# A two-layer graph network on one core: VectorE's group and key work set apart in single steps, wider offset loads, and another schedule of sort columns

**Trace summary.** How to read it: one execution, slowest core, us unless ns; L and a number is a source line. 1 busy time by engine, 2 the same in 40 slices (tenths; PEclk the granted TensorE clock), 3 DMA queues, 4 the chain that set the end, 5 groups by cost and what they waited for, 6 DMA issues and landing times.

```text
span 1249.1 us, 22643 instructions
## 1 busy us (share of the span) xinstructions
PE 1014.1 (81%) x5476; PEld 744.9 (60%) x5476; DVE 1011.9 (81%) x3611; ACT 742.1 (59%) x1929; POOL 864.5 (69%) x873
## 2 busy tenths in 40 slices
PE   4589969898989679999999977787777778777775
PEld 3478847776777547777777755565545544433432
DVE  7999979999999887777777659999978876555554
ACT  4799639999899246665656259885678760000000
POOL 1687747777777677777776027777777777777774
PEclk7699969999899879999999989989899997778887
DMA  5011223333333536666666233333333333444443
GB/s 152 2 24 38 39 75 102 102 99 102 102 103 102 158 92 186 199 198 195 186 202 191 99 134 102 104 102 105 106 102 103 103 104 106 119 122 122 122 123 90
DMA packets 81117, 144.17 MB, mean 115 GB/s; under 512 B 17494, under 2 KB 55860, under 8 KB 80996
## 3 DMA queue, kind: packets, MB, share of 16 engines
q0 software_dynamic: 40096, 103.20, 30.2%
q1 hardware_dynamic: 40900, 39.55, 9.5%
HBM read 109.61 MB, written 32.99 MB: 114 GB/s over the span
## 4 chain that ended last, share of the span: by engine, by line
DVE 34%; PE 33%; POOL 10%; issue 10%; DMA 8%; ACT 4%; DVEq 1%; POOLq 0%; SPq 0%; ACTq 0%
PE bank L1253 15%; PE bank L1368 11%; POOL rows L477 10%; DVE x_sb L912 9%; DMA rows<-table,idx 8%; DVE oh_m L897 5%; DVE oh_t L845 5%; ACT oh_f L530 3%; PE bank L1234 3%; DVE oh_p L833 2%; DVE oh_m L900 2%; DVE oh_f L838 2%; DVE pos_acc L720 1%; DVEq L904 1%; DVE mask L685 1%
## 5 line engine op out<-in xcount | busy, mean ns | idle before, releaser
L477 POOL DMA_INDIRECT rows<-table,idx x784 | 767.9, 979 | 313.6 <-issue 209.7
L1253 PE MATMUL bank<-rows,oh_m 128*128 x1808 | 628.8, 443 | 170.0 <-DMA rows<-table,idx 55.6
L1253 PEld LDWEIGHTS bank<-rows,oh_m 128*128 128x128 f32 x1808 | 316.3, 208 | 312.7 <-issue 290.4
L912 DVE TENSOR_TENSOR x_sb<-x_sb,bank 128x256 f32 x904 | 371.9, 411 | 8.4 <-PE bank L1253 6.9
L1234 PE MATMUL bank<-oh_t,oh_f 125*128 125x220 bf16 (+3 forms) x2425 | 320.2, 253 | 13.5 <-ACT oh_f L530 13.0
L530 ACT ACTIVATE oh_f<-oh_p,ew_part 125x128 bf16<-125x128 f16 x800 | 304.8, 692 | 36.3 <-DVE oh_p L833 36.2
L530 ACT ACTIVATE oh_f<-oh_p,hi 125x128 f16<-125x128 f16 x400 | 269.8, 675 | 87.1 <-DVE oh_p L833 87.0
L1234 PEld LDWEIGHTS bank<-oh_t,oh_f 125*128 125x128 f16 (+1 forms) x2425 | 258.5, 119 | 94.7 <-ACT oh_f L530 15.4
L530 ACT ACTIVATE oh_f<-oh_p,lo 125x128 f16<-125x128 f16 x400 | 270.9, 677 | 0.0
L845 DVE TENSOR_SCALAR oh_t<-iota_t,pos_t 125x220 bf16<-125x220 f16 (+3 forms) x725 | 204.0, 301 | 38.4 <-PE bank L1253 37.2
L900 DVE TENSOR_SCALAR oh_m<-iota_p,local 128x128 f32<-128x128 f32 x464 | 144.8, 312 | 76.8 <-PE bank L1253 75.8
(11 more groups left out here) (175 smaller groups left out, 637.1 us busy)
## 6 DMA issues: line engine op xcount, KB each, us to landing
table<-stage SPq DMA_DIRECT2D x100, 256.0 KB, 3.0
rows<-table,idx POOLq DMA_INDIRECT x784, 2.8
table<-stage SPq DMA_DIRECT2D x25, 128.0 KB
x_sb<-in_x_dram SPq DMA_DIRECT2D x1, 3072.0 KB
out_dram<-rows SPq DMA_DIRECT2D x24, 128.0 KB
w_sb<-in_L_gnn_weight_dram SPq DMA_DIRECT2D x2, 1024.0 KB, 7.6
scattered<-pay,place POOLq DMA_INDIRECT x75, 2.6
w_sb<-in_L_gnn_weight_dram SPq DMA_DIRECT2D x1, 256.0 KB, 17.2
```

The lines of the kernel that those rows point to most:

```text
L477: pool.indirect_dma_start(out=ring_rows(s)[:, g % RR, :], out_offset=None, in_=table[:, :], in_offset=bass.IndirectOffsetOnAxis(ap=idx[s % ...
L912: V.tensor_tensor(acc[:, ds(off, D)], acc[:, ds(off, D)], message_bank(s, t), ALU.add).then_inc(s_acc, 1)
L1253: TE.matmul(message_bank(m, t), oh_m[:, (MS[m] + t) % OR, :], rows_flat[m][:, ds(slot, D)], start=True, stop=True).then_inc(s_msg, 1)
```

**Starting point.**

| | before |
|---|---|
| median of 3 runs | 1248.33 us (1246.1 to 1248.78) |
| the profiled execution | 1251.05 us, span 1249.1 us |
| busy: PE, DVE, ACT, POOL | 1014.1, 1011.9, 742.1, 864.5 us |
| gathers of rows (GpSimd) | x784, 979 ns each, 767.9 us |
| sums of messages (VectorE) | x904, 411 ns each, 371.9 us |
| share of the chain that ended last | DVE 34%, PE 33%, POOL 10%, issue 10%, DMA 8%, ACT 4% |

**Task.**

```python
# x [3125, 256] f32; src, dst, edge_type_8 [50000] i32 (edges sorted by dst); edge_weight [50000] f32
h = maximum(layernorm(x), 0)
x = x + segment_sum((h @ W0)[src] * edge_weight[:, None], dst, 3125) + b0       # layer 0
h = maximum(layernorm(x), 0)
xt = einsum('ni,rio->rno', h, W1)                                              # 8 relations
x = x + relu(segment_sum(xt[edge_type_8, dst], src, 3125) + b1)                # layer 1
```

**Change tried.**

`keys` and `positions` are cut into eight pieces each, put into steps of a running phase (or, for the second chunk, columns 64 to 71 of the first sort and steps 0 to 7 of the first phase) where they had stood in one block between phases. The comparison that makes a group's `oh_p` is issued at the start of a step (in the first sort, two columns early), and the products that read it follow at the step's end. One load brings eight block offsets to registers, not four. Many waits of VectorE for its own last instruction move to just ahead of the next reader. The sort columns of the second chunk begin at step 10 of the first phase, and of the third chunk's 110 columns the first 45 lie in the first 30 steps of the second phase. The fields `hi32` and `lo32` lie elsewhere in memory. The pieces of `keys` between the first two and the last, and those of `positions`, are the same instructions as before.

```diff
+    OL = 8
...
+    EARLY, SOON = 30, 45
...
     def at_step(m, c):
 
-        return c * (TS[m] - ENDING) // CCS[m + 1]
+        if m == 1:
+            return c * EARLY // SOON if c < SOON else EARLY + (c - SOON) * (TS[m] - ENDING - EARLY) // (CCS[m + 1] - SOON)
+        begin = 10 if m == 0 else 0
+        return begin + c * (TS[m] - ENDING - begin) // CCS[m + 1]
...
-        first, last = chain(m) + 24, TS[m] - ENDING + 2
+        first, last = chain(m) + 24, TS[m] - ENDING - 8
...
-        hi32, lo32 = ([sb_over(f"ew_part{k}", f"{n}32_{k}", [EP, CC], f32, off=j * CC * 4) for k in range(2)]
-                      for j, n in enumerate(("hi", "lo")))
+        assert 2 * max(CCS[CH:]) <= EC and max(CCS[CH:]) <= CCS[0]
+        hi32 = [sb_over(f"ew_part{2 * k}", f"hi32_{k}", [EP, CCS[0]], f32) for k in range(2)]
+        lo32 = [sb_over(f"ew_part{1 + k}", f"lo32_{k}", [EP, EC - CCS[0]], f32, off=k * CCS[0] * 4) for k in range(2)]
...
-            def step(ins):
+            def mark(ins):
                 steps[0] += 1
                 ins.then_inc(s_dve, 1)
+
+            def settled():
+
                 dve.wait_ge(s_dve, steps[0])
+
+            def step(ins):
+                mark(ins)
+                settled()
...
+            KEY_PIECES, POSITION_PIECES = 8, 8
+
+            def keys(s, piece=None):
                 node, other = (dst_i, src_i) if s < CH else (src_i, dst_i)
                 hi, lo = (hi16, lo16) if s < CH else (hi32, lo32)
                 as_i = own(tmp_i, s)
                 as_f, key_lo, key_hi, row_f = (own(a, s) for a in scratch)
-                step(V.tensor_scalar(as_i, chunk(node, s), P - 1, None, ALU.bitwise_and))
-                step(V.tensor_copy(key_lo, as_i))
-                step(V.tensor_copy(row_f, chunk(other, s)))
-                if s >= CH:
-                    step(V.tensor_copy(as_f, chunk(type_i, s)))
-                    step(V.scalar_tensor_tensor(row_f, as_f, float(NP), row_f, ALU.mult, ALU.add))
-                step(V.tensor_copy(as_i, row_f))
-                step(V.tensor_scalar(as_i, as_i, 4, None, ALU.logical_shift_right))
-                step(V.tensor_copy(key_hi, as_i))
-                step(V.scalar_tensor_tensor(as_f, key_hi, -float(KEY_LOW), row_f, ALU.mult, ALU.add))
-                step(V.tensor_scalar(own(hi[s % 2], s), key_hi, 1.0, None, ALU.add))
-                step(V.scalar_tensor_tensor(own(lo[s % 2], s), as_f, float(P), key_lo, ALU.mult, ALU.add))
+                settled()
+                if piece in (None, 0):
+                    if s >= CH:
+                        V.tensor_copy(as_f, chunk(type_i, s))
+                    V.tensor_copy(row_f, chunk(other, s))
+                    mark(V.tensor_scalar(as_i, chunk(node, s), P - 1, None, ALU.bitwise_and))
+                    if piece is None:
+                        settled()
+                if piece in (None, 1):
+                    if s >= CH:
+                        V.scalar_tensor_tensor(row_f, as_f, float(NP), row_f, ALU.mult, ALU.add)
+                    mark(V.tensor_copy(key_lo, as_i))
...
+                if piece in (None, 7):
+                    step(V.scalar_tensor_tensor(own(lo[s % 2], s), as_f, float(P), key_lo, ALU.mult, ALU.add))
...
-            def sort_fields(s, c, group, r):
+            def sort_places(s, c):
+
+                places, _ = ring_of(s)
+                dve.wait_ge(s_sortfree, c + (G + col0(s)))
+                V.tensor_tensor(places[:, c // G % FR, :, :], iota_g16[0:EP, :, :], over_places(pos_p[s % 2], c),
+                                ALU.is_equal).then_inc(s_ohp, 1)
+
+            def sort_values(s, c):
 
                 places, into = ring_of(s)
-                dve.wait_ge(s_sortfree, c + (G + col0(s)))
-                V.tensor_tensor(places[:, r, :, :], iota_g16[0:EP, :, :], over_places(pos_p[s % 2], c),
-                                ALU.is_equal).then_inc(s_ohp, 1)
+                group, r = c // G, c // G % FR
                 if s < CH:
                     dve.wait_ge(s_ohp, group + col0(s) // G + 1)
                     V.tensor_tensor(into[0][:, r, :, :], places[:, r, :, :], over_places(hi16[s % 2], c), ALU.mult)
...
-                    tile_off[s % 3][0:1, t:t + LAG], engines=[mybir.EngineType.DVE], min_val=0,
+                    tile_off[s % 3][0:1, t:min(t + OL, TS[s])], engines=[mybir.EngineType.DVE], min_val=0,
...
+                assert m in (0, CH) or TS[m - 1] % OL == LAG
+                got = None
                 for t in range(TS[m]):
                     back = (m, t - LAG) if t >= LAG else (m - 1, TS[m - 1] - LAG + t) if m not in (0, CH) else None
-                    if back and t % LAG == 0:
+                    if back and back[1] % OL == 0:
                         got = offsets(*back)
                     if back and t % 2 == 0:
                         dve.wait_ge(s_msg, MS[back[0]] + back[1] + 2)
                     if m + 1 < NS:
-                        for c in columns_at(m, t):
-                            if c % G == 0:
-                                sort_fields(m + 1, c, c // G, c // G % FR)
-                            sort_tile(m + 1, c)
+                        here = columns_at(m, t)
+                        first = [c for c in here if c % G == 0]
+                        for c in first:
+                            sort_places(m + 1, c)
+                        for c in here:
+                            if not first or c < first[0]:
+                                sort_tile(m + 1, c)
                     if side:
                         side(t)
                     if t + AH < TS[m]:
@@ -931,19 +1008,27 @@
                     elif m + 1 < NS:
                         one_hot(m + 1, t + AH - TS[m])
                     if back:
-                        accumulate(back[0], got[t % LAG], back[1])
+                        accumulate(back[0], got[back[1] % OL], back[1])
                         if summed and back[0] == m:
                             summed(back[1] + 1)
+                    if m + 1 < NS:
+                        for c in here:
+                            if first and c >= first[0]:
+                                if c % G == 0:
+                                    sort_values(m + 1, c)
+                                sort_tile(m + 1, c)
                     if after:
                         after(t)
...
+                return got
...
+                if 0 <= t - chain(m) - 26 < KEY_PIECES:
+                    keys(s, t - chain(m) - 26)
...
+                if 0 <= t - (TS[m] - ENDING - 4) < POSITION_PIECES:
+                    positions(s, t - (TS[m] - ENDING - 4))
...
+                    if m == 0 and t < POSITION_PIECES:
+                        positions(1, t)
...
                 steps_of_phase(m, side=both_sides(m))
-                if m + 2 < NS:
-                    keys(m + 2)
-                    positions(m + 2)
...
+                if 64 <= c < 64 + KEY_PIECES:
+                    keys(1, c - 64)
...
+            sort_places(0, 0)
             for c in range(CP):
                 if c % G == 0:
-                    sort_fields(0, c, c // G, c // G % FR)
+                    sort_values(0, c)
                 sort_tile(0, c)
+                if c % G == G - 2 and c + 2 < CP:
+                    sort_places(0, c + 2)
                 rank_part(c)
...
-            keys(1)
-            positions(1)
...
-                if t == TS[1] + 7:
-                    keys(CH + 1)
-                if t == TS[1] + 11:
-                    positions(CH + 1)
```

More of the change, by code:

```diff
@@ L658, in buckets @@
                 step(V.tensor_copy(own(bucket, s), own(tmp_i, s)))
-            def keys(s):
+            KEY_PIECES, POSITION_PIECES = 8, 8
+            def keys(s, piece=None):
                 node, other = (dst_i, src_i) if s < CH else (src_i, dst_i)
@@ new lines, in keys @@
+                if piece in (None, 1):
+                    if s >= CH:
+                        V.scalar_tensor_tensor(row_f, as_f, float(NP), row_f, ALU.mult, ALU.add)
+                    mark(V.tensor_copy(key_lo, as_i))
+                    if piece is None:
+                        settled()
+                if piece in (None, 2):
+                    mark(V.tensor_copy(as_i, row_f))
+                    if piece is None:
+                        settled()
+                if piece in (None, 3):
+                    mark(V.tensor_scalar(as_i, as_i, 4, None, ALU.logical_shift_right))
+                    if piece is None:
+                        settled()
@@ new lines, in keys @@
+                if piece in (None, 4):
+                    mark(V.tensor_copy(key_hi, as_i))
+                    if piece is None:
+                        settled()
+                if piece in (None, 5):
+                    mark(V.scalar_tensor_tensor(as_f, key_hi, -float(KEY_LOW), row_f, ALU.mult, ALU.add))
+                    if piece is None:
+                        settled()
+                if piece in (None, 6):
```

(83 more changed lines are left out.)

**After the run.** The kernel now needs 1.9% more time.

The changed kernel took 1271.26 us (median of 4 runs, 1268.48 to 1273.54) against 1248.16 us: 1.0188 times as long, interval 1.0168 to 1.0207. The forecast was 1223 us, between 1205 and 1240.

The account below looks back on a forecast made before the run. Limits were taken as ScalarE in the first sort, VectorE in phase 0, TensorE in phase 1 and GpSimd in layer 1; savings of 7 + 7 + 5 + 4 + 2 = 25 us gave 1223 us, between 1205 and 1240.

Parts of the forecast that it names:

- 0.69 us a group of ScalarE's time goes to the wait for the comparison, 7 us to gain in the first sort: First sort: issuing the oh_p comparison two columns early removes ScalarE's wait in some 12 of 25 groups; perhaps 7 us.
- VectorE's instructions limit phase 0, gathers could run 1.25 us apart, 7 us to gain: Phase 0: VectorE is full, 252.45 of 257 us; fewer loads and waits there save 7 us, at most 10.
- the floor of 246 us: Phase 0: the time GpSimd's 196 gathers need at 1.25 us apart where nothing holds them.
- half the offset loads at 0.34 us each: Phase 0: half of VectorE's offset loads go, 28 there at 0.34 us each, within that phase's 7 us.
- the preparation of the next chunk (`keys` and `positions`) leaves the boundary between layer 0's phases, 5 us: Boundary to phase 1: VectorE's keys and positions leave the chain, where gathers and TensorE wait; 5 of 5.5 us.
- sorting 45 of the third chunk's columns in the first 30 steps of phase 1 is worth 4 us: Phase 1, bounded by TensorE: early columns use its slack of 6 us per 50 in the first steps; 4 us.
- The danger that was named for the slower side: Start of phase 1: 45 columns in 30 steps overfill VectorE and ScalarE, delaying messages and gathers; about 1256 us, slower 0.07.
- layer 1 is GpSimd's, 2 us from its boundaries: Layer 1: 392 gathers fill 492 of 500 us, VectorE's savings are nearly all off the path; 2 us from boundaries.
- 18 us had been forecast for the phases: The terms after the first sort: phase 0 7 us, boundary 5 us, phase 1 4 us, layer 1 2 us.

**Why the prediction was wrong.**

**Main cause of the outcome.** Issuing the first sort's comparison two columns early removed the one wait a group that broke VectorE's run of instructions: without it, each of them starts before the one ahead has ended. GpSimd's 75 scatters (indirect DMA instructions) run at the same time and went from 92.4 to 118.3 us in sum, so their data came back 26 us later; VectorE stood for 22.7 us waiting for it, and the first gather started 21.1 us later. With that one comparison back at its products, and all the rest of the change kept, the kernel took 1250.5 us instead of 1271.3 (the kernel before: 1247.0 in those runs). With the comparison left early but a wait put behind it, it took 1250.0 us; with a wait of another kind ahead of the products 1251.4 us; with a small copy in its place, which delays VectorE about half as much but leaves no break, 1269.2 us and scatters of 118.6 us (the kernel before: 1245.8 in the runs of these last two). It is the break that decides the loss, not its place. With a break once a group no scatter took over 1.9 us in any of these kernels; without one 21 did in the changed kernel and 18 in the one with the copy. How the break does it is not shown. In the kernel before, one scatter started only after the break, 0.36 us into a product with two more behind it, and took 1.25 us; in the changed kernel one that started 0.46 us into such a product took 2.08 us.

**Step: 0.69 us a group of ScalarE's time goes to the wait for the comparison, 7 us to gain in the first sort.** Wrong from the start, and it could have been read. ScalarE was busy for 60.00 of the 60 us between 60 and 120 us in the kernel before; the gap between two runs of scalings was its other work, which the chain lists as pieces of their own between the run of 56.55 us and that of 61.22 us:

```profile
60.52 0.21 ACT hT L550
60.73 0.49 ACT h L544
```

In that stretch no ScalarE time was waiting for VectorE. From 120 to 165 us ScalarE did wait for the comparison, 7.8 us in sum, and 4.5 us in the changed kernel; the sort's result was taken up 2.6 us earlier (160.56 against 163.11 us), and 3.1 us earlier with only the early comparison put into the kernel before. That is what was there of the 7 us, and it was lost in VectorE's wait for the scatters. The sum left out the engine that had little slack to give: GpSimd's last scatter started at 152.4 us, the copy that brings the data back at 155.5 us, and with the 2.8 us that it took to land the data was in by about 158 us, less than 6 us before VectorE used it at 163.95. So of 26 us more of scatters only some 6 could hide.

**Step: VectorE's instructions limit phase 0, gathers could run 1.25 us apart, 7 us to gain.** VectorE was nearly full, but what it gave up did not come back as time. The gathers of phase 0 took 1004 ns before, against 967 ns in layer 1 where VectorE has room; the floor of 246 us was read from that less disturbed stretch. With comparisons split from their products in the phases, the gathers took 1017 ns or more, and phase 0 262.0 us or more, against 260.6. Putting them back together, with their waits, brought the gathers to 991 ns, phase 0 to 259.3 us and the kernel from 1250.5 to 1243.9 us. So the order of VectorE's instructions changes how long a gather takes, and less work on VectorE does not by itself shorten the phase.

**Term: half the offset loads at 0.34 us each.** An eight-wide load has a median of 596 ns against 343, so little is saved, and it is worth nothing: with four a load again the kernel took 1243.1 us and phase 0 257.5 us.

**Step: the preparation of the next chunk (`keys` and `positions`) leaves the boundary between layer 0's phases, 5 us.** This agrees in size: from the second chunk's index to the third's the changed kernel took 273.1 us against 278.0. Nothing was run with this part alone; the kernel that had only the early comparison, and so kept the old boundary, took 277.3 us there, and those without the old boundary 272.4 to 274.0 us.

**Step: sorting 45 of the third chunk's columns in the first 30 steps of phase 1 is worth 4 us.** Not so: with the columns spread evenly again the kernel took 1244.3 us against 1243.9, and that stretch 274.0 against 272.7. The danger that was named for the slower side, ScalarE and VectorE crowded in those 30 steps, does not show in these times either. The time ended on the slower side by a way that the prediction did not have.

**Step: layer 1 is GpSimd's, 2 us from its boundaries.** Right in kind, as its 392 gathers took 967 ns each before and after, but the 2 us did not come: the layer took 509.6 and 509.4 us.

Put together: the early comparison in the first sort costs about 20 us (ratios to the kernel before of 1.0188 and 1.0026), the split in the phases 6.6 us, and everything else together gains 3.1 us (1243.9 against 1247.0), where 18 us had been forecast for the phases.

What is not settled: the early comparison put alone into the kernel before cost 14.2 us, not 20, with scatters of 113.2 us. The missing 5 us of scatters lie between 52 and 73 us: with the same unbroken run, but a group's turn of 4.62 us instead of 4.26, none was held there. The kernel with the small copy had that turn too, and none held there, so the moments of meeting make this part; what makes the changed kernel's turn shorter was not tried alone. Nor is it known why a scatter that starts 0.2 us ahead of the first product got through an unbroken run (1.33 us) and one that starts 0.28 us ahead did not (2.84 us).

**What to carry to other kernels.**

A wait of VectorE for its own last instruction cost it about 0.1 us here, and taking it away made GpSimd's DMA instructions 28% longer in sum. Before such a wait is removed, find what GpSimd does at the same time, and how long before its use that work is done. Before a gap on an engine is called a wait, read the engine's busy time in that stretch; a full engine has no gap. And a floor for one engine's rate is to be taken from the stretch with the same neighbours, not from a quiet one.

**What the runs showed of the hardware.**

An indirect DMA instruction of GpSimd that started at the head of VectorE's unbroken run, a sum and three products with two operands in SBUF each, was held until the run of products was over: it took 2.84 us instead of 1.19. All 21 instructions of the changed kernel that took over 1.9 us ended 1.06 to 1.10 us after the last product of a group of three or four. Not every one is held: with a start 0.2 us ahead of the first product one took 1.33 us in an unbroken run of three. Let VectorE finish one instruction before it starts the next, 0.1 us later, once in that run, and the same instruction at the same place took 1.40 us. The Trainium skill says in "SBUF — State Buffer", section "Who interferes with whom", that a VectorE instruction with two SBUF inputs contends with a GpSimd instruction that reads SBUF, and that the ports they share are an exclusive lock. The timeline agrees that such a GpSimd instruction is held and not merely slowed (1.15 us from the last product to its end, its own length). The section tells of one instruction's length as the blocking time; here it was the whole run of three products, 1.4 us, and the measurement decides.

Held scatters could fall into step with VectorE: 2.82 us and 0.30 us of issue make 3.12 us, and a group's turn there is 3.16 us (bias adds at 82.85 and 86.01 us), so after the scatter of 82.93 us that of 86.06 us met the same run again. The one after it, at 89.20 us, found VectorE idle and took 1.19 us.

A register load on VectorE's queue took 596 ns in the median with eight offsets, 343 ns with four.
